# A decoder layer on one core: the same calls in another sequence per engine in four stretches of iterations

**Profile.** One profiled execution on the slowest core, in us unless ns is written; L12 is line 12 of the kernel. 1 busy time (PEld: TensorE's weight loads), 2 busy tenths in 40 slices (PEclk: granted clock), 3 DMA queues, 4 the chain that ended last, 5 costly groups with the idle time before them and its releaser, 6 DMA issues.

```text
span 759.1 us, 15584 instructions
## 1 busy us (share of the span) xinstructions
PE 630.1 (83%) x5411; PEld 460.9 (61%) x5411; DVE 538.6 (71%) x1197; ACT 407.5 (54%) x751; POOL 472.7 (62%) x618
## 2 busy tenths in 40 slices
PE   3485979999999998897988979898998888899940
PEld 2462426575765756465564648575756677899940
DVE  8474577888878887877878866868677463666528
ACT  1115555656576564554745574766566633455524
POOL 1110252767768687786876845767677777676655
PEclk9676889999999998899989999999999998999975
DMA  4456557586784964726436475747324395498328
GB/s 170 91 122 223 123 154 175 159 216 141 209 199 139 224 153 107 185 64 162 102 96 151 144 193 157 178 153 184 104 78 155 122 305 169 148 316 294 100 81 268
DMA packets 103918, 123.61 MB, mean 163 GB/s; under 512 B 10102, under 2 KB 79870, under 8 KB 103841
## 3 DMA queue, kind: packets, MB, share of 16 engines
q1 hardware_dynamic: 98432, 113.76, 54.1%
q0 software_dynamic: 4544, 8.47, 3.3%
q10 hardware_dynamic: 864, 0.39, 0.2%
HBM read 74.76 MB, written 48.35 MB: 162 GB/s over the span
## 4 chain that ended last, share of the span: by engine, by line
PE 47%; DVE 21%; issue 8%; POOL 7%; DMA 6%; ACT 6%; SPq 3%; ACTq 0%; DVEq 0%; POOLq 0%
PE small L645 9%; DVE max_a L1130 7%; PE small L577 6%; PE sums L496 6%; PE big L342 3%; DMA k_stack<-parts_dram 3%; PE big L482 3%; PE big L344 3%; PE big L343 3%; DVE fold_w L1378 2%; PE small L563 2%; DVE buffer L1201 2%; PE big L458 2%; POOL buffer L1571 1%; ACT key_or_y L760 1%
## 5 line engine op out<-in xcount | busy, mean ns | idle before, releaser
L1130 DVE TENSOR_REDUCE max_a<-big 128x4 f32<-128x1024 f32 x100 | 119.2, 1218 | 52.1 <-PE big L458 52.1
L851 ACT ACTIVATE probs<-big 128x1024 f32<-128x1024 f32 x112 | 108.5, 1031 | 63.8 <-PE big L482 63.6
L1579 POOL TENSOR_TENSOR buffer<-buffer,rec_b 128x1024 f32<-128x1024 f32 x32 | 60.9, 1905 | 65.7 <-DVE rec_b L1221 65.7
L1616 POOL DMA_INDIRECT xs_dram<-xn,slots x64 | 64.9, 1015 | 50.0 <-DVE slots L1290 35.4
L496 PE MATMUL sums<-probs,v_cols 128*32 128x256 f32 x1024 | 84.9, 405 | 3.4 <-DVE max_a L1130 3.1
L1571 POOL TENSOR_TENSOR buffer<-buffer,max_b 128x1024 f32<-128x1024 f32 x32 | 61.0, 1905 | 29.4 <-DVE max_b L1205 29.2
L577 PE MATMUL small<-buffer 128*128 128x128 f32 x512 | 62.9, 282 | 0.9 <-DVE buffer L1230 0.9
L577 PEld LDWEIGHTS small<-buffer 128*128 128x128 f32 x512 | 60.1, 196 | 4.1 <-issue 4.0
L645 PE MATMUL small<-setup_or_hidden 128*128 128x128 f32 x432 | 55.6, 283 | 3.0 <-ACT setup_or_hidden L913 1.1
L645 PEld LDWEIGHTS small<-setup_or_hidden 128*128 128x128 f32 x432 | 51.9, 197 | 5.9 <-ACT setup_or_hidden L913 3.4
L458 PE MATMUL big<-k_stack,q_stack 48*128 48x256 bf16 x400 | 41.4, 287 | 13.6 <-DMA k_stack<-parts_dram 11.1
(11 more groups left out here) (280 smaller groups left out, 1792.7 us busy)
## 6 DMA issues: line engine op xcount, KB each, us to landing
fold_gh<-w_dram SPq DMA_DIRECT2D x18, 512.0 KB
setup_or_hidden<-w SPq DMA_DIRECT2D x27, 322.0 KB
buffer<-a_all SPq DMA_DIRECT2D x16, 512.0 KB, 6.1
buffer<-u_all SPq DMA_DIRECT2D x16, 512.0 KB, 6.6
u_all<-buffer SPq DMA_DIRECT2D x30, 256.0 KB, 3.8
parts_dram<-parts SPq DMA_DIRECT2D x32, 192.0 KB, 2.4
q_stack<-parts_dram SPq DMA_DIRECT2D x32, 192.0 KB, 4.9
k_stack<-parts_dram SPq DMA_DIRECT2D x32, 192.0 KB, 5.6
```

Source lines behind the costliest of these rows:

```text
L851: eng.activation(probs[u % NPROB][:, :, :].rearrange("p h s -> p (h s)"), big.at("key", b, u)[:, :], ACT.Exp, scale=SCALE_A).then_inc(sem[ ...
L1130: eng.tensor_reduce(max_a[:, m, h0:h0 + 4].rearrange("p (a half) -> p half a", half=2), big.at("max", b, u)[:, :].rearrange("p (half a t) ...
L1579: eng.tensor_tensor(s_b[:, m, :, :], s_b[:, m, :, :], rec_b[:, m, :].unsqueeze(2).to_broadcast([P, NX, T2]), ALU.mult).then_inc(sem["p_b"], 1)
L1616: eng.indirect_dma_start(xs_dram, bass.IndirectOffsetOnAxis(ap=slots[:, b, at:at + 1], axis=0), xn3[b % 2][:, m, :], None, bounds_check=NE ...
```

**Timings so far.**

| what | value |
|---|---|
| time, median of 3 runs | 758.7 us (757.44 to 764.84) |
| the profiled execution: its time, its span | 761.09 us, 759.1 us |
| TensorE matmul busy | 630.1 us (83%) |
| VectorE busy | 538.6 us (71%) |
| GpSimd busy | 472.7 us (62%) |
| ScalarE busy | 407.5 us (54%) |
| mean granted TensorE clock | 0.917 of full speed |
| chain that ended last | TensorE 47%, VectorE 21%, issue 8%, GpSimd 7%, DMA 6%, ScalarE 6% |

**Computes.**

```python
x = x + attn(layernorm(x), Wq, Wk, Wv, Wout)             # 16 heads of 8, softmax over 256 keys
x = x + xattn(layernorm(x), ctx, ctx, mask, ...)         # 16 heads of 64 over 64 context rows, masked softmax
x = x + moe(layernorm(x), w_router, w1, b1, w2, b2)      # 8 experts of 512, the two best of each token
# scores = q @ k.T / sqrt(dk);  attn = softmax(scores) @ v;  out = attn @ Wout.T
# moe: logits = x @ w_router.T; softmax of the top 2; sum of gate * (gelu(x @ w1[e].T + b1[e]) @ w2[e].T + b2[e])
```

**Change tried.** The one loop of each of the five programs becomes four, over iterations -6 to -1, 0 to 4, 5 to 9 and 10 to 15 (SyncE has 9 on its own), with a sequence of calls for each; calls that do nothing in a stretch are left out. The first calls after the loop are in another order too. No called function is changed, and each keeps its count. Of the diff: TensorE and GpSimd in iterations 5 to 9 and SyncE in 5 to 8 (the added lines; the sequence before is above, in the kernel).

```diff
@@ tensor_program
+        for j in range(5, 10):
+            l, a, bb, d, c = j + 4, j + 2, j + 1, j, j - 1
+            t = [tile_at(j, k) for k in range(5)]
+            warm(bb, "turn_x2")
+            turn_attn(bb)
+            turn_x3(d - 1)
+            project(bb)
+            turn_max(a)
+            warm(bb, "turn_p")
+            route(c)
+            turn_x(l)
+            max_scores(a + 1, 0)
+            rank(c)
+            turn_p(d, 0)
+            turn_x2(bb)
+            turn_p(d, 1)
+            key_scores(a, 0)
+            turn_p(d, 2)
+            turn_p(d, 3)
+            cross_scores(bb, 0)
+            qk(l)
+            key_scores(a, 1)
+            max_scores(a + 1, 1)
+            cross_scores(bb, 1)
+            key_scores(a, 2)
+            max_scores(a + 1, 2)
+            cross_out(d)
+            max_scores(a + 1, 3)
+            key_scores(a, 3)
+            times_v(a, 0)
...
+            values(a + 1)
+            max_scores(a + 1, 4)
...
+            turn_o(bb + 1)
+            max_scores(a + 1, 7)
...
@@ gpsimd_program
+        for j in range(5, 10):
+            l, a, bb, d, c = j + 4, j + 2, j + 1, j, j - 1
+            t = [tile_at(j - 1, k) for k in range(5)]
+            mask_keep(bb)
+            rest_a(bb)
+            weigh_p(d, 0)
+            root_b(bb, 0)
+            weigh_p(d, 1)
+            scatter(c)
+            sub_max(d + 1, 0)
+            split_rest(l)
+            weigh_experts(c)
+            for e in SPLIT.get(j, ()):
+                split_w1(e)
+            add_bo(bb)
+            name_tokens(c + 2)
+            root_b(d, 1)
+            root_a(l + 1)
+            sub_max(d + 1, 1)
...
@@ sync_program
+        for j in range(5, 9):
+            l, a, bb, d, c = j + 4, j + 2, j + 1, j, j - 1
+            t = [tile_at(j, k) for k in range(5)]
+            load_x(l + 1)
+            for e in SPLIT.get(j, ()):
+                load_w1(e)
+            load_keys(bb + 1)
+            load_values(d + 1)
+            store_parts(l)
             for e in SPLIT.get(j, ()):
                 store_w1(e)
-            tile_step(t[2])
-            tile_step(t[3])
             load_stacks(l)
```

More of the change, by code:

```diff
@@ L647, in down @@
             last.then_inc(sem["down"], 1)
-        for j in range(-6, NB):
+        for j in range(-6, 0):
             l, a, bb, d, c = j + 4, j + 2, j + 1, j, j - 1
             t = [tile_at(j, k) for k in range(5)]
[L652 to L667, removed]
             if j == -2:
@@ L671, in tensor_program @@
                     value_side(n)
-            project(bb)
-            up(t[1])
+            for n in UNITS.get(j, ())[0:1]:
+                key_side(n)
+                value_side(n)
+            turn_attn(bb)
+            turn_max(a)
+            if j == -4:
+                fold(0, fxk, fxq)
+                fold(1, fxk, fxq)
+            if j == -4:
+                vectors()
+            project(bb)
+            turn_x(l)
+            for n in UNITS.get(j, ())[1:2]:
+                key_side(n)
+                value_side(n)
+            max_scores(a + 1, 0)
[11 more added lines that the diff above has]
+            key_scores(a, 3)
+            times_v(a, 1)
+            times_v(a, 2)
+            key_scores(a, 4)
+            times_v(a, 3)
+            max_scores(a + 1, 4)
+            key_scores(a, 5)
+            key_scores(a, 6)
+            if j == -4:
+                fold(2, fxv, fxo)
+                fold(3, fxv, fxo)
+                value_bias()
+            times_v(a, 4)
+            times_v(a, 5)
+            max_scores(a + 1, 5)
+            key_scores(a, 7)
+            times_v(a, 6)
+            times_v(a, 7)
+            max_scores(a + 1, 6)
+            values(a + 1)
+            turn_o(bb + 1)
+            max_scores(a + 1, 7)
+        for j in range(0, 5):
+            l, a, bb, d, c = j + 4, j + 2, j + 1, j, j - 1
+            t = [tile_at(j, k) for k in range(5)]
+            for n in UNITS.get(j, ())[0:1]:
+                key_side(n)
+                value_side(n)
+            turn_attn(bb)
+            turn_x3(d - 1)
+            project(bb)
             turn_max(a)
@@ new lines, in tensor_program @@
+        for j in range(10, NB):
+            l, a, bb, d, c = j + 4, j + 2, j + 1, j, j - 1
+            t = [tile_at(j, k) for k in range(5)]
+            turn_s(t[0])
+            turn_s(t[1])
+            turn_attn(bb)
+            up(t[0])
+            turn_x3(d - 1)
+            turn_s(t[2])
+            up(t[1])
+            project(bb)
+            route(c)
+            turn_max(a)
+            up(t[2])
+            turn_x(l)
+            down(t[0])
+            rank(c)
+            turn_p(d, 0)
+            max_scores(a + 1, 0)
+            down(t[1])
+            turn_x2(bb)
+            key_scores(a, 0)
+            max_scores(a + 1, 1)
+            turn_p(d, 1)
+            down(t[2])
+            key_scores(a, 1)
+            turn_p(d, 2)
+            turn_p(d, 3)
+            cross_scores(bb, 0)
+            qk(l)
+            cross_scores(bb, 1)
+            key_scores(a, 2)
+            max_scores(a + 1, 2)
+            cross_out(d)
+            max_scores(a + 1, 3)
+            times_v(a, 0)
+            key_scores(a, 3)
+            times_v(a, 1)
+            key_scores(a, 4)
+            times_v(a, 2)
+            key_scores(a, 5)
+            times_v(a, 3)
+            key_scores(a, 6)
+            times_v(a, 4)
+            key_scores(a, 7)
+            max_scores(a + 1, 4)
+            times_v(a, 5)
+            max_scores(a + 1, 5)
+            times_v(a, 6)
+            times_v(a, 7)
+            max_scores(a + 1, 6)
@@ L922, in weigh_second @@
             last.then_inc(sem["weighed_1"], 1)
-        for j in range(-6, NB):
+        for j in range(-6, 0):
             l, a, bb, d, c = j + 4, j + 2, j + 1, j, j - 1
             t = [tile_at(j, k) for k in range(5)]
+            apply_a(l)
+            exp_a(a - 1, 7)
+            keep_o(bb)
+            keep_v(a)
             if j == -2:
@@ L929, in scalar_program @@
                     key_keep(n)
+            keep_max(a)
+            keep_attn_t(bb)
+            for n in UNITS.get(j, ())[0:1]:
+                key_keep(n)
+            keep_xt(l)
+            apply_x2(bb)
+            keep_x2t(bb)
+            for n in UNITS.get(j, ())[1:2]:
+                key_keep(n)
+            part_qk(l)
+            exp_a(a, 0)
+            exp_a(a, 1)
+            exp_a(a, 2)
+            exp_a(a, 3)
+            exp_a(a, 4)
+            keep_a(bb + 1)
+            exp_b(d + 1, 0)
+            exp_a(a, 5)
+            exp_a(a, 6)
+        for j in range(0, 5):
+            l, a, bb, d, c = j + 4, j + 2, j + 1, j, j - 1
+            t = [tile_at(j, k) for k in range(5)]
             exp_a(a - 1, 7)
@@ L933, in scalar_program @@
             keep_v(a)
-            keep_s(t[0])
-            apply_x3(d - 1)
-            keep_s(t[1])
             for n in UNITS.get(j, ())[0:1]:
                 key_keep(n)
+            apply_x3(d - 1)
+            keep_attn_t(bb)
+            keep_x3t(d - 1)
+            apply_a(l)
+            keep_max(a)
+            keep_xt(l)
+            for n in UNITS.get(j, ())[1:2]:
+                key_keep(n)
+            apply_x2(bb)
+            keep_p(d, 0)
+            keep_x2t(bb)
+            keep_p(d, 2)
+            part_qk(l)
+            exp_a(a, 0)
+            exp_a(a, 1)
+            exp_b(d + 1, 0)
+            exp_a(a, 2)
+            keep_a(bb + 1)
+            exp_a(a, 3)
+            exp_a(a, 4)
+            exp_a(a, 5)
+            exp_a(a, 6)
+        for j in range(5, 10):
+            l, a, bb, d, c = j + 4, j + 2, j + 1, j, j - 1
+            t = [tile_at(j, k) for k in range(5)]
+            exp_a(a - 1, 7)
+            keep_o(bb)
+            exp_b(d, 1)
+            apply_x3(d - 1)
+            keep_v(a)
+            apply_a(l)
+            keep_attn_t(bb)
+            keep_x3t(d - 1)
+            keep_max(a)
+            keep_xt(l)
+            apply_x2(bb)
+            keep_p(d, 0)
+            keep_x2t(bb)
+            exp_a(a, 0)
+            keep_p(d, 2)
+            exp_a(a, 1)
+            part_qk(l)
+            keep_a(bb + 1)
+            exp_a(a, 2)
+            exp_b(d + 1, 0)
+            exp_a(a, 3)
+            exp_a(a, 4)
+            exp_a(a, 5)
+            exp_a(a, 6)
+        for j in range(10, NB):
+            l, a, bb, d, c = j + 4, j + 2, j + 1, j, j - 1
+            t = [tile_at(j, k) for k in range(5)]
+            exp_a(a - 1, 7)
+            apply_a(l)
+            keep_o(bb)
+            keep_v(a)
+            keep_s(t[0])
+            exp_b(d, 1)
+            keep_s(t[1])
+            apply_x3(d - 1)
             keep_attn_t(bb)
@@ L1391, in vector_program @@
         constants()
-        for j in range(-6, NB):
+        for j in range(-6, 0):
             l, a, bb, d, c = j + 4, j + 2, j + 1, j, j - 1
             t = [tile_at(j, k) for k in range(5)]
+            max_keep(a, 6)
```

(206 more changed lines are left out.)

96 lines of the change are left out of this document (29 added, 67 removed).

**Forecast.** TensorE was taken to bound the first five full iterations, but not alone the next five. Savings of 2, 7.5, 2 and 2.5 us were summed to 14 us off 758.7, so 745 us, range 729 to 764 us.

**Effect.** Run time went down by 1.3%.

The changed kernel takes 749.5 us (median of 4 runs, 747.43 to 754.42) against 760.2 us of the kernel before (4 runs, one more than the 3 whose median was 758.7 us): a ratio of 0.987, 95% interval 0.984 to 0.991. The profiled execution took 750.13 us, its span is 748.1 us.

A forecast was written before the change was run, and what follows sets the result against it.

The forecast's parts named there:

- The sum of 14 us: Whole kernel: the savings of all stretches together, 14 us off 758.7 us, so 745 us.
- the tail hardly changes: After the last iteration: the time was to stay nearly the same, with no saving counted.
- Iterations 0 to 4, 2 us off: First five full iterations: TensorE bounds them, so another order was to save only 2 us for the five together.
- TensorE is busy 30.4 of 32 us: Iteration from 186 us, at a clock of 1.00: under 2 us per iteration left for another order to fill.
- Iterations 5 to 9, 7.5 us off for the wait on `split_w1`: Iterations 5 to 9: `split_w1` ahead of `sub_max(1)` and `root_a` was to save 1.5 us in each of five.
- Half of its gaps were to go: Iterations 5 to 9: of TensorE's 3 us of gaps per iteration, 1.5 us was to be saved.
- The opening, 2 us off: Six opening iterations, TensorE idle 40.9 of 120 us: later scores and earlier other work were to save 2 us.
- From iteration 10 on, 2.5 us off: From iteration 10: waits mostly on expert tiles and DMA landings; another order was to save perhaps 2.5 us.
- 0.4 us were put down for each of six iterations: From iteration 10: the saving per iteration from another order, perhaps 0.4 us in each of six.
- The way to a slower time, a fall of the clock in the first five iterations: First five iterations: a new gap takes the clock from 1.00 to 0.89, 3.4 us each, 776 us; slower had chance 0.18.

**Why the prediction was right in its time and wrong in its terms.**

The main cause of the measured outcome: from iteration 10 on, two of TensorE's calls stand elsewhere. The matmuls of the third expert tile's `up` stand in front of `turn_x`, and the first `max_scores` behind `down` and the first `turn_p`, so TensorE works where it had waited for a small PSUM buffer and for the stacks: in iterations 10 to 12 its idle time fell from 12.4 to 5.0 us, and the clock of iteration 10 rose from 0.92 to 1.00. With these two calls put back, and all else as changed, the kernel took 760.2 us, the time before, instead of 749.5 us; iterations 10 to 12 went from 106.3 to 117.7 us (119.0 us before). With only the late sequences of all engines it took 744.6 us. The two places are needed but are not enough: TensorE's late sequence without those of the other engines took 788.7 us. The two moves alone, in the kernel before, were not run, nor were the other engines' late sequences without TensorE's.

- **The time.** 745 us were predicted, with 729 to 764 us as the range; 749.5 us were measured. The sum of 14 us was 11 us by the spans, but its terms were mostly elsewhere: the opening and iterations 0 to 9, booked with 11.5 us of gain, lost 3.9 us, and the rest, booked with 2.5 us, gained 14.9 us. That the total came close is luck. The step that the tail hardly changes held: from the begin of iteration 15 on it took 119.9 us before and 120.2 us after.
- **Iterations 0 to 4, 2 us off.** Wrong in sign: they became 4.3 us longer. The step that TensorE is busy 30.4 of 32 us, and so leaves little to fill, was right, and for the same reason there was something to lose. ScalarE's new sequence puts `key_keep` ahead of `apply_x3`, and TensorE waited 0.9 us at `turn_x3` in four iterations. A profile of the same early sequences without a fall of the clock in these iterations (of the kernel with only the third tile's `up` put back) has 161.9 us, 1.3 us over the 160.6 us before; the profile of the change, with two falls, has 164.9 us. With `apply_x3` first it is 159.9 us, though that kernel's time, 748.1 us, is not clear of the noise from 749.5 us.
- **Iterations 5 to 9, 7.5 us off for the wait on `split_w1`.** This step failed. It read the 33.2 us that SyncE's queue waited as a cost of these iterations, but only 13.1 us in three waits lie in them. The waits went, as forecast, and yet the five iterations gained 0.6 us. SyncE's queue now stands for the last matmuls of the cross-attention ahead of the store, and of the wait of 4.3 us in iteration 6 only some 2.3 us were won: the stacks landed 3.2 us after the begin of the next iteration, where it had been 5.5 us. And the queue was not what set the pace: TensorE itself waited for the stacks only 3.9 us in four waits in these iterations before, 2.0 us in one after, and other waits took their place. Half of its gaps were to go, but in iterations 5 to 8 TensorE was idle 15.5 us before and 15.6 us after. The 2.4 us that these four iterations did gain are busy time (112.1 to 109.6 us), with the clock of iterations 6 and 8 at 0.94 where it was 0.89. Iteration 9 gave back 1.8 us: there TensorE waited 2.5 us for VectorE's `x2t_lo` in a single wait after the change, where the longest such wait before was 1.6 us.
- **The opening, 2 us off.** Not seen: 122.2 us against 122.0 us. The wait of 8.4 us for the stacks went down to 2.4 us, but other waits took its place: 4.9 us for VectorE's `xt_lo` in two waits (1.3 us in one before) and 4.8 us for ScalarE's `xn` (2.8 us before). Five profiles with the new opening have 122.2 to 124.5 us, three with the old one 121.9 to 123.5 us: no gain shows.
- **From iteration 10 on, 2.5 us off.** The term that was mis-sized most: it was 14.9 us. The estimate rested on one row, of iteration 13, with 28.2 us busy of 35 us; iteration 10, 43.0 us long with a clock of 0.92, was not looked at by itself. With the first tile work beside the attention it was the longest of iterations 0 to 13; TensorE's waits there were few, 1.2 us at `turn_x` and 2.7 us for the stacks, but the clock fell in the second of them and stayed at half speed for 6.8 us. Where 0.4 us were put down for each of six iterations, iteration 10 gained 7.2 us, iteration 11 3.1 us and iteration 12 2.4 us.
- **The way to a slower time, a fall of the clock in the first five iterations.** It came in part: two falls of 3.4 us each, in iterations 2 and 3, which took 34.5 us each instead of 32.7 us, where a cost of 3.4 us each was feared. A fall by itself lengthened an iteration by some 1.5 us, as these iterations took 33.0 us with the same sequences and no fall.

**What to carry to other kernels.**

Cut the loop at its own iterations and read each stretch's busy time, gaps and clock before estimating what another order can bring; here the room was in the longest iteration, and not in the one that was read as typical. When a row gives a total over the whole kernel, ask for the same row in the stretch that is argued about: of 33.2 us, 13.1 us lay there. A long wait in a queue that feeds TensorE is worth at most what TensorE itself waits for it. Here one engine's order could not be moved alone: where calls share PSUM buffers, the readers' old order brought larger waits.

**What was not expected of the hardware.**

The granted clock fell in one execution and not in another with the same calls in the same order. Iterations 0 to 4 have the same sequences in four of the profiled kernels (the changed one and those with late calls of TensorE put back). In two of them the clock fell in iterations 2 and 3, in one in iteration 1 alone, and in one in none of the five, with the same wait of 0.9 us at `turn_x3` in each. A fall of 3.4 us lengthened an iteration by some 1.5 us (34.5 against 33.0 us). The last two of these profiles were taken on another chip than the one with both calls put back, so the chip may have a part in it. But one and the same kernel on one chip varies too: 11 runs of the kernel with the third tile's `up` put back took 751.2 to 756.9 us, at mean clocks from 0.928 in the fastest to 0.917 in the slowest.
